# Window attention: keys and queries as four 64x64 tiles at once, with the second copy of each patch holding the other image

### What is the reference?

```python
WS, NH, HD, N = 7, 8, 8, 49                       # 7x7 windows, 8 heads of 8 channels
xw = window_partition(layernorm(x))               # block 1 rolls the image by 3 first
qkv = (xw @ qkv_w.T + qkv_b).reshape(B_, N, 3, NH, HD).transpose(2, 0, 3, 1, 4)
attn = einsum('bhnd,bhmd->bhnm', q * HD**-0.5, k) + rpb     # + mask in block 1
attn = softmax(attn, axis=-1)
o = einsum('bhnm,bhmd->bhnd', attn, v)
x = x + window_reverse(o @ proj_w.T + proj_b)
```

### Which lines change?

Keys and queries of the next row are made together in slot 1, as four 64x64 tiles, in the two banks of quarter 1 and 3. Each 64x64 tile of weights sees one half of the partitions, so the second copy of a patch now holds the two halves swapped: it is written by two transfers a row (by VectorE for the first row), and GpSimd copies once. Quarter 1's biased scores go to `e` in SBUF, as quarter 0's did. ScalarE copies keys and queries in slot 1 (before: keys at the end of slot 0, queries in slot 2), ahead of the exponential of that slot. The clears at the start of an attention go from GpSimd to VectorE. The diff, without the declarations, the text network's waits and what follows from renamed semaphores:

```diff
+        def twin(half, j, t):
+            return xw[64 * half:64 * half + 64, j, :].rearrange("p (w t m) -> p w t m", w=NW, t=2)[:, :, t, :]
         def value_rows(half, odd):
-            return scores[0:2 * WN, 0, half, :]...
+            return scores[0:2 * WN, 0, half ^ odd, :]...
@@ gpsimd
                     for part in window_parts(shifted, j, k):
-                        for twin in range(2):
-                            last = pool.tensor_copy(window_view(xw[:, j, :], part, twin), image_view(xn, j, part))
+                        last = pool.tensor_copy(window_view(xw[:, j, :], part, 0), image_view(xn, j, part))
-                pool.memset(qf[:, :, ROW:], 0.0).then_inc(zeroed, 1)
-                pool.memset(vb[:, :, :, :], 0.0).then_inc(zeroed, 1)
                 def prep(c):
                     stage(0, 0, 0)
+                    mask_heads(0, 0, 0)
                     stage(0, 1, 1)
-                    for q in range(4):
+                    for q in range(1, 4):
                         mask_heads(0, 0, q)
@@ tensor
-                def k_product(j, c):
...
-                    pe.matmul(gp[:, :ROW], p["wk"], one_of_twins(j), start=True, stop=True).then_inc(k_mm, 1)
-                def q_product(j, c):
-                    pe.wait_ge(k_out, CREDIT + BC + c + 1)
-                    pe.matmul(gp[:, :ROW], p["wq"], one_of_twins(j), start=True, stop=True).then_inc(q_mm, 1)
+                def kq_products(j, c):
+                    if c == 0:
+                        pe.wait_ge(first_exchanged, blk + 1)
+                    else:
+                        pe.wait_ge(exchanged, 32 * ((NCH - 1) * blk + c))
+                        pe.wait_ge(biased, CREDIT + BQ + 4 * (c - 1) + 2)
+                    for half in range(2):
+                        rows, weights = slice(64 * half, 64 * half + 64), p["wq"] if half else p["wk"]
+                        for image in range(2):
+                            m = pe.matmul(scores[64 * image:64 * image + 64, 1, half, :ROW], weights[rows, rows],
+                                          twin(half, j, half ^ image), start=True, stop=True)
+                    m.then_inc(kq_mm, 1)
@@ score
-                    if q == 2:
+                    if q >= 2:
                         pe.wait_ge(biased, CREDIT + BQ + g + 1 - 2)
                     else:
                         pe.wait_ge(centred, CREDIT + BQ + g + 1 - 2)
                     if q == 2:
                         pe.wait_ge(vt_out, CREDIT + 2 * (BC + c + 1))
+                    if q == 3 and not is_last(c):
+                        pe.wait_ge(k_out, CREDIT + BC + c + 2)
+                        pe.wait_ge(q_out, CREDIT + BC + c + 2)
@@ tensor slot
-                    if q == 2 and ahead:
-                        text_read(k, 4 * j + 2)
-                        q_product(1 - j, c + 1)
...
                     if q == 0:
                         v_products(j, c)
+                    if q == 1 and ahead:
+                        kq_products(1 - j, c + 1)
                     if q == 1:
                         text_steps(k, 4 * j + 1, c)
                     if behind:
                         values(jb, cb, qb)
-                    if q == 0 and ahead:
-                        k_product(1 - j, c + 1)
@@ scalar
-                    act.activation(kf[:, j, :], gp[:, :ROW], ACT.Identity, bias=p["bk"]).then_inc(k_out, 1)
+                    act.activation(kf[:, j, :], scores[:, 1, 0, :ROW], ACT.Identity, bias=p["bk"]).then_inc(k_out, 1)
...
-                    act.activation(qf[:, j, 0:ROW], gp[:, :ROW], ACT.Identity, scale=HD ** -0.5,
+                    act.activation(qf[:, j, 0:ROW], scores[:, 1, 1, :ROW], ACT.Identity, scale=HD ** -0.5,
                                    bias=p["bq_scaled"][:, :]).then_inc(q_out, 1)
@@ scalar slot
                         pt_copy(cb, qb, 1)
-                    if q == 2 and ahead:
+                    if q == 1 and ahead:
+                        k_copy(1 - j, c + 1)
                         q_copies(1 - j, c + 1)
...
                         exponential(*quarter_before(c, q))
                     if q == 0:
                         vt_copy(j, c)
-                    if q == 0 and ahead:
-                        k_copy(1 - j, c + 1)
@@ vector
                 def with_bias(q):
-                    return e[:, q] if q == 0 else scores[:, q % 2, :, :NH * WN]
+                    return e[:, q] if q < 2 else scores[:, q % 2, :, :NH * WN]
...
+                def prep(c):
+                    dve.memset(qf[:, :, ROW:], 0.0).then_inc(zeroed, 1)
+                    dve.wait_ge(staged, CREDIT + BC + 1)
+                    for half in range(2):
+                        m = dve.tensor_copy(twin(half, 0, 1), twin(1 - half, 0, 0))
+                    m.then_inc(first_exchanged, 1)
+                    dve.memset(vb[:, :, :, :], 0.0).then_inc(zeroed, 1)
@@ sync
+                def exchange(c):
+                    sp.wait_ge(staged, CREDIT + BC + c + 1)
+                    for half in range(2):
+                        sp.dma_start(twin(half, c % 2, 1), twin(1 - half, c % 2, 0)).then_inc(exchanged, 16)
...
+                for c in range(1, NCH):
+                    exchange(c)
+                    if c % 2 == 0 and c <= 12:
+                        text_weights(6 * blk + c // 2 - 1)
```

More of the change, by code:

```diff
@@ L60 @@
     "ln_mean ln_centred ln_squared ln_var ln_logged ln_rstd ln_scaled ln_normed ln_added mlp_up mlp_gelu "
-    "mlp_down mlp_closed mlp_written at_staged at_k_masked at_resid at_zeroed at_q_mm at_q_out at_k_mm "
+    "mlp_down mlp_closed mlp_written at_staged at_k_masked at_resid at_zeroed at_kq_mm at_q_out "
     "at_k_out at_vt_mm at_vt_out at_scores at_biased at_maxed at_centred at_exped "
@@ L396, in attention @@
     staged, resid, zeroed, k_masked = s("at_staged"), s("at_resid"), s("at_zeroed"), s("at_k_masked")
-    q_mm, q_out, k_mm, k_out = s("at_q_mm"), s("at_q_out"), s("at_k_mm"), s("at_k_out")
+    kq_mm, q_out, k_out = s("at_kq_mm"), s("at_q_out"), s("at_k_out")
+    first_exchanged, exchanged = s("at_first_exchanged"), s("at_exchanged")
     vt_mm, vt_out = s("at_vt_mm"), s("at_vt_out")
@@ L427, in value_rows @@
         def value_rows(half, odd):
-            return scores[0:2 * WN, 0, half, :].rearrange("p (w h d) -> p w h d", w=NW, d=2 * HD)[:, :, :, odd * HD:odd * HD + HD]
+            return scores[0:2 * WN, 0, half ^ odd, :].rearrange("p (w h d) -> p w h d", w=NW, d=2 * HD)[:, :, :, odd * HD:odd * HD + HD]
         def schedule(emit_prep, emit_slot, finish, eng, unrolled=False):
@@ L558, in _ @@
             def _(pe):
-                def one_of_twins(j):
-                    return xw[:, j, :].rearrange("p (w t m) -> p w t m", w=NW, t=2)[:, :, 0, :]
-                def k_product(j, c):
[L563 to L567, removed]
-                    pe.matmul(gp[:, :ROW], p["wk"], one_of_twins(j), start=True, stop=True).then_inc(k_mm, 1)
-                def q_product(j, c):
-                    pe.wait_ge(k_out, CREDIT + BC + c + 1)
-                    pe.matmul(gp[:, :ROW], p["wq"], one_of_twins(j), start=True, stop=True).then_inc(q_mm, 1)
+                def kq_products(j, c):
[10 more added lines that the diff above has]
+                    m.then_inc(kq_mm, 1)
                 def v_products(j, c):
@@ L645, in text_read @@
                     b = TL * text.STEPS if base is None else base
-                    if s == 2:
-                        pe.wait_ge(text.step, CREDIT + b + text.CENTRE)
                     if s == 3:
                         pe.wait_ge(text.step, CREDIT + b + text.LOG)
-                    if s == 6 and base is not None:
+                    if s == 7 and base is not None:
                         pe.wait_ge(text.step, CREDIT + b + text.EXP)
@@ L653, in text_read, with projection @@
                         pe.wait_ge(text.final, CREDIT + 2)
-                def projection(c, q_row):
+                def projection(c):
                     pe.wait_ge(o_out, CREDIT + 2 * (BC + c + 1))
[L657 to L660, removed]
+                    if c > 0:
+                        pe.wait_ge(proj_out, CREDIT + BC + c)
                     for half in range(2):
@@ L671, in text_steps @@
                     if s == 1:
-                        pe.wait_ge(k_out, CREDIT + BC + c + 2)
+                        pe.wait_ge(proj_out, CREDIT + BC + c - 1)
                         pe.wait_ge(text.step, CREDIT + b + text.ADD)
@@ L675, in text_steps @@
                     if s == 2:
-                        pe.wait_ge(q_out, CREDIT + BC + c + 2)
                         pe.wait_ge(text.step, CREDIT + b + text.SQUARE)
@@ L694, in prep @@
                 def prep(c):
-                    pe.wait_ge(zeroed, CREDIT + 2 * (blk + 1))
-                    k_product(0, 0)
-                    q_product(0, 0)
+                    kq_products(0, 0)
+                    pe.wait_ge(zeroed, CREDIT + 2 * blk + 1)
                     score(0, 0, 0)
@@ L706, in slot @@
```

(32 more changed lines are left out.)

### What does the profiler show before the change?

The page is one execution under the profiler, slowest core; times in us unless marked ns, Lnnn a source line. Parts: engine busy times, 40 slices in busy tenths (PEclk is TensorE's granted clock), DMA queues, the critical chain, the costliest instruction groups (busy, mean ns, idle before and its releaser), DMA issues. The chain is left out here.

```text
span 1937.6 us, 44402 instructions
## 1 busy us (share of the span) xinstructions
PE 1608.7 (83%) x15576; PEld 636.2 (33%) x15576; DVE 1362.0 (70%) x1949; ACT 1349.0 (70%) x2676; POOL 1313.8 (68%) x1474
## 2 busy tenths in 40 slices
PE   7699997969999889868777767777677687699999
PEld 3365653225656523312222222222221122233332
DVE  5588885138888632799999999999999625522221
ACT  6588887667888776866776677776665477455555
POOL 4766673056877431599999999999999614455553
PEclk9799998999999899876766776766765699899999
DMA  2000000000000000556665555666555000355553
GB/s 80 4 6 9 6 6 2 1 4 3 9 9 6 3 1 1 119 120 138 134 134 129 119 119 129 135 134 133 124 119 119 22 1 1 69 111 115 120 120 81
DMA packets 61901, 130.45 MB, mean 67 GB/s; under 512 B 19264, under 2 KB 38528, under 8 KB 59392
## 3 DMA queue, kind: packets, MB, share of 16 engines
q1 hardware_dynamic: 61696, 127.73, 29.3%
HBM read 110.27 MB, written 17.44 MB: 66 GB/s over the span
## 5 line engine op out<-in xcount | busy, mean ns | idle before, releaser
L1487 POOL TENSOR_TENSOR mb_hc<-mb_hst,mb_crep 128x396 f32<-128x396 f32 x512 | 516.5, 1028 | 39.5 <-DVE mb_hst L1443 34.9
L1443 DVE TENSOR_TENSOR_SCAN mb_hst<-mb_da,mb_carry,mb_dr 128x396 f32<-128x396 f32 x448 | 470.7, 1051 | 0.0
L1307 ACT ACTIVATE mb_da<-mb_rep,a_t 128x396 f32<-128x396 f32 x512 | 304.4, 618 | 151.6 <-DVE mb_hst L1443 144.5
L1429 DVE TENSOR_TENSOR mb_dr<-mb_rep,mb_brep 128x396 f32<-128x396 f32 x512 | 292.9, 572 | 5.0 <-issue 5.0
L1257 PE MATMUL mb_ysum<-mb_hc,pack_mamba 128*32 128x396 f32 x1024 | 164.7, 728 | 107.4 <-POOL mb_hc L1487 107.2
L499 POOL TENSOR_TENSOR at_km<-at_kf,pack_base 128x784 f32<-128x784 f32 x128 | 192.2, 1515 | 51.4 <-ACT at_kf L744 51.4
L1687 ACT ACTIVATE me_hid<-me_ps,pack_moe 128x396 f32<-128x396 f32 x256 | 137.4, 588 | 124.4 <-PE me_ps L1624 124.4
L1675 POOL TENSOR_TENSOR me_xm<-y,me_spread 128x396 f32<-128x396 f32 x128 | 130.5, 1026 | 129.2 <-PE me_ps L1624 78.2
L1245 PE MATMUL mb_brep<-mb_bc,pack_mamba 32*128 32x396 f32 x256 | 159.8, 713 | 28.9 <-DVE mb_dr L1429 28.3
L240 POOL TENSOR_TENSOR cn_sq<-cn_xs 128x396 f32<-128x396 f32 x82 | 69.7, 852 | 166.4 <-DVE cn_xs L212 166.0
L771 ACT ACTIVATE at_pt<-at_tp 98x512 f32<-98x512 f32 x256 | 137.8, 590 | 26.7 <-PE at_tp L610 26.5
(11 more groups left out here) (218 smaller groups left out, 3243.9 us busy)
## 6 DMA issues: line engine op xcount, KB each, us to landing
mb_rep<-dt_rows SPq DMA_DIRECT2D x128, 396.0 KB, 6.4
mb_crep<-c_rows SPq DMA_DIRECT2D x128, 198.0 KB, 8.4
me_spread<-c_rows SPq DMA_DIRECT2D x32, 792.0 KB, 8.1
dt_rows<-mb_dtu SPq DMA_DIRECT2D x32, 396.0 KB, 2.4
out_dram<-me_tok SPq DMA_DIRECT2D x32, 99.0 KB
tx_w<-txt_w_dram SPq DMA_DIRECT2D x12, 129.0 KB, 2.1
pack_swin<-swin_dram SPq DMA_DIRECT2D x2, 649.5 KB, 5.5
pack_mamba<-mamba_dram SPq DMA_DIRECT2D x1, 1040.5 KB, 8.3
```

What stands on the lines that cost most here:

```text
L1307: act.activation(da[:, g % DAB, :], rep[:, k % 2, w % 4, 0, :], ACT.Exp, scale=p["A"][:, w:w + 1]).then_inc(decay, 1)
L1429: dve.tensor_tensor(dr[g % DRB][:, :CH], rep[:, k % 2, w % 4, 1, :], brep[g4 % 2][:, :CH], ALU.mult).then_inc(driven, 1)
L1443: dve.tensor_tensor_scan(hst[:, g % HSB, :], da[:, g % DAB, :], dr[g % DRB][:, :CH], before, ALU.mult, ALU.add).then_inc(scanned, 1)
L1487: pool.tensor_tensor(hc[:, g % HCB, :], hst[:, g % HSB, :], crep[:, k % 2, w // 4, :], ALU.mult).then_inc(hc_done, 1)
```

### How fast was the old version?

| what | before |
|---|---|
| median time of 3 runs | 1938.59 us (1936.9 to 1938.91) |
| the profiled execution's time, its span | 1939.4 us, 1937.6 us |
| first and last score product of the two attentions | 77.5 us, 659.5 us |
| TensorE busy, 100 to 300 us (first attention) | 49.48, 49.06, 49.40, 48.74 us of 50 each |
| VectorE busy in the same stretches | 43.98, 43.65, 43.36, 45.42 us |
| ScalarE busy in the same stretches | 43.51, 44.36, 43.80, 44.44 us |
| GpSimd busy in the same stretches | 34.40, 35.56, 35.48, 32.00 us |
| ScalarE copy of transposed scores (L771) | 590 ns mean, two to a quarter |
| ScalarE exponential (L765) | 863 ns mean, one to a quarter |
| VectorE bias, maximum, subtraction (L904, L909, L917) | 0.97 us each, 150 to 350 us |

### Did it help?

Run time went up by 0.84%.

The changed kernel takes 1953.85 us (median, 1952.65 to 1954.29) against 1938.75 us: 15.1 us slower, under 1% but clear of the noise, with a ratio of 1.0084 (95% interval 1.0072 to 1.0096). Its profiled execution spans 1952.4 us against 1937.6 us.

A forecast was written before the change was run, and what follows sets the result against it. TensorE was taken to bound attention. Per row -0.9 +1.3 gives +0.4 us, +12 us over 30 rows; the starts give -8, so about +4, less a little for overlap: 1941 us, range 1914 to 1957.

The forecast's parts named there:

- The chain of waits: Each row: values' copy, score 2, joint product, two ScalarE copies, exponential of quarter 0, transposes; with slot 2's wait, 1.3 us added.
- TensorE set the pace before: In attention of the kernel before: TensorE busy 49.40 of 50 us, VectorE and ScalarE 43 to 44; a row about 14.3 us.
- Four 64x64 tiles save TensorE 0.9 us a row: Keys and queries made together in slot 1 should cost TensorE 0.82 instead of 1.74 us per row.
- TensorE stands idle three times a row: Waits for values' copy 0.3 us, exponential of quarter 0 0.5 us, slot 2's copies of transposed scores 0.5 us.
- The start gives 8 us: Each attention's start: 3.51 us clear no longer ahead of first patch, fewer patch copies; 4 us shorter each, -8 in all.
- Taking a little off the sum because idle times overlap: Whole kernel: idle times of different engines often overlap, so a little comes off the sum of about +4 us.
- The other side: If ScalarE's later exponential does not delay the transposes, TensorE stays the limit: 1904 us; chance of faster overall 0.36.
- The two transfers a row that swap the halves do not matter: Transfers writing the patch's swapped second copy have more than a slot to land and should cost nothing.

### Why was the prediction right, and where it was not?

The forecast was 1941 us with a range of 1914 to 1957 us, and slower was the likeliest outcome (0.47). The measured 1953.85 us lies in the range, 13 us above the forecast and 3 us below the upper end. The chain of waits was forecast as it came. The size was not: 2 us slower was forecast and 15 us measured, and it is the width of the range that covers this.

**The main cause.** Making keys and queries together shortens TensorE's work but puts them on a chain that every row passes through: the products of the values, ScalarE's copy of them, the score product of quarter 2 (score 2), the joint product of keys and queries, two copies by ScalarE, then the exponential of quarter 0 behind them in ScalarE's fixed order, then the transposes. With nothing changed but the exponential put ahead of the two copies, the kernel took 1929.75 instead of 1953.85 us (2 of these 24 us can be the difference between the two measurements of the kernel before, 1936.7 and 1938.75 us), and TensorE's wait for it between 100 and 300 us fell from 10.5 to 2.2 us.

**TensorE set the pace before: right.** It was busy 49.40 of 50 us between 200 and 250 us; after, 44.04. A row of 332 instructions, with 1150 in 50 us, makes 14.4 us, not the 14.3 us of the forecast; the rows measured 14.36 us, and nothing hangs on it.

**Four 64x64 tiles save TensorE 0.9 us a row: right.** The joint product takes 0.81 us, where the two full ones took 0.87 and 0.86. With full products in the same place the kernel took 1980.17 us, 26.3 us more, and a row 0.83 us more. The Trainium skill, page TensorEngine Tiling (Array Packing), section Key Properties, says that different tiles can load weights and multiply in parallel. The trace agrees: two products' work in 0.81 us against 1.73 us one after the other.

**TensorE stands idle three times a row: right in kind, a little small.** The forecast had 0.3 us for the values' copy, 0.5 us for the exponential and 0.5 us for the copies of the transposed scores. The waits for the values' copy, the exponential and the copies of transposed scores grew by 3.8, 8.5 and 8.2 us in 200 us, 13.4 rows: 0.28, 0.63 and 0.61 us. A row grew by 0.51 us where 0.4 was forecast; 28 rows make 14.1 us.

**The start gives 8 us: the step that failed.** Each attention was to start 4 us earlier, with the clears off GpSimd and fewer patch copies. The starts did get shorter, by 3.4 and 3.5 us, but the first rows grew by 2.8 and 5.2 us, so that start and first row together cost 1.1 us instead of giving about 7. The forecast counted the first rows among 30 steady ones, at 0.4 us more each. They hold the same chain, and much of it runs while TensorE is granted 1.2 GHz. Lines from the start and the first row of the second attention, in the timeline of the changed kernel (the row starts at 441.68 us):

```profile
438.80 2.06 DVE L909 TENSOR_TENSOR at_e<-at_e,at_mx 128x784 f32<-128x784 f32 x1
...
443.39 1.59 PE L601 MATMUL at_scores<-at_km,at_qf 64*64 64x392 f32 x8 [1.76 <-ACT at_vb L752]
444.72 1.56 PE L570 MATMUL at_scores<-at_xw,pack_swin 64*64 64x392 f32 x8
...
448.21 0.66 PE L613 MATMUL at_tp<-pack_base,at_e 64*98 64x64 f32 x16 [1.93 <-ACT at_e L759]
```

TensorE waits 1.76 us for the values' copy (L601) and 1.93 us for the exponential (L613), and the joint product (L570) takes 1.56 us by its record, against 0.88 us in a steady row. With the exponential ahead of the copies the first rows fell from 16.22 and 17.35 to 13.55 and 13.91 us; in the kernel before with the changed start alone they were 13.19 and 11.86 us, where the kernel before had 13.40 and 12.11 us, and it took 1932.73 us against 1936.7 us. So the start's gain was lost to the new order, not to the clears on VectorE.

**Taking a little off the sum because idle times overlap: wrong.** These lie one behind the other in a row and nearly add up: 1.52 us of growth less the 0.92 us saved is 0.60 us, and a row grew by 0.51 us.

**The other side, 1904 us if the exponential holds nothing up: too low.** With the exponential ahead of the copies TensorE waits for it 2.2 us in 200 us, about as in the kernel before (2.0 us), and the kernel took 1929.75 us: the waits for the values' copy (4.3 us) and for the copies of transposed scores (9.0 us) remain. With the joint product ahead of score 2 instead, the wait for the values' copy is 0.3 us and that for the exponential 4.2 us, and the kernel took 1922.96 us. The two orders were not tried together.

**The two transfers a row that swap the halves do not matter: right as far as the runs show.** They land in 2.6 us (median), TensorE shows no wait for them between 100 and 300 us, and instructions are as long as before in this stretch (exponential 860 against 864 ns, copy of transposed scores 593 against 589, score products 514 against 515). The kernels with the exponential ahead of the copies and with the joint product ahead of score 2 keep all transfers and are faster than the kernel before. No run leaves them out.

### What carries over to other kernels?

When work of the busiest engine is made cheaper, ask where the new form lies in each engine's fixed order: a product that used to fill another's wait may now stand behind it, and its copies ahead of something that the busy engine needs. Follow one period of the loop through all engines and add what lies on the chain; here moving one ScalarE instruction past two others was worth 24 us, almost as much as the cheaper product itself (26.3 us). And look at the first pass of a loop by itself: it can take back what a shorter start gives.

### What did the runs show of the hardware?

In the kernel before, the granted clock rose once in the second attention and stayed; in the changed kernel, whose TensorE stood idle more, it rose later, fell again and rose a second time. Stretches of the kernel before (length, then busy us and instructions by engine, with TensorE first; the third number from the end is the clock):

```profile
436.00:444.00 8.00, 7.84 (x58) 4.05 (x50) 5.76 (x6) 2.74 (x6) 3.53 (x4) 0.50 0.00 0
445.00:453.00 8.00, 7.64 (x186) 4.72 (x185) 7.83 (x10) 6.56 (x12) 5.90 (x10) 1.00 0.02 6
```

Stretches of the changed kernel:

```profile
436.00:446.00 10.00, 7.78 (x64) 3.97 (x56) 7.80 (x7) 1.57 (x4) 4.03 (x3) 0.50 0.11 22
446.00:449.00 3.00, 1.07 (x24) 0.72 (x24) 1.97 (x3) 1.91 (x4) 1.99 (x2) 0.98 0.00 0
450.00:456.00 6.00, 5.87 (x127) 3.98 (x128) 4.35 (x5) 2.75 (x5) 3.66 (x5) 0.50 0.30 60
457.00:462.00 5.00, 4.74 (x120) 3.34 (x112) 3.96 (x5) 4.08 (x9) 0.00 (x0) 1.00 0.01 3
```

Before the rise in the kernel before, TensorE had been busy 7.84 of 8 us. In the changed kernel it was busy only 1.07 of the 3 us at the high clock, and 6 us at 0.50 followed. Read in stretches of 1 us, about 11 of the 17.35 us of its first row lay at 1.2 GHz, against 3 of 12.11 us in the kernel before and 7 of 13.91 us with the exponential ahead of the copies. So part of the first row's cost is matmuls at 1.2 GHz.

VectorE's subtraction with both inputs in SBUF took 1.81 and 2.06 us at the two starts of the changed kernel, begun while GpSimd spread the keys, against a median of 974 ns over the attentions. Lines of the changed kernel at the start of the first attention:

```profile
72.94 4.45 POOL L502 TENSOR_TENSOR at_km<-at_kf,pack_base 128x784 f32<-128x784 f32 x3
...
74.40 0.97 DVE L896 TENSOR_TENSOR at_e<-at_scores,bias 128x784 f32<-128x784 f32 x1 [1.39 <-PE at_scores L601]
...
76.41 1.81 DVE L909 TENSOR_TENSOR at_e<-at_e,at_mx 128x784 f32<-128x784 f32 x1
```

The addition of the bias (L896), with one input in PSUM, took its usual 0.97 us beside the same GpSimd instructions. The Trainium skill, page SBUF — State Buffer, section Who interferes with whom, says that a VectorE instruction with two SBUF inputs contends with a GpSimd instruction that reads SBUF. The two starts agree: in both, the subtraction ended 0.83 us after GpSimd's instruction did (77.39 and 440.03 us), as if it had waited for that end. An overlap does not always lengthen VectorE's instruction: at 197.63 us the same subtraction took 0.97 us although GpSimd began a two-input multiplication of 128x128 at 197.85 us.
